# Windowed attention on 8 cores: order of the score columns, and v turned in 16 pieces with rows 8 apart

**Trace summary.** The page is one execution under the profiler, slowest core; times in us unless marked ns, Lnnn a source line. Parts: engine busy times, 40 slices in busy tenths (PEclk is TensorE's granted clock), DMA queues, the critical chain, the costliest instruction groups (busy, mean ns, idle before and its releaser), DMA issues. The chain is left out here.

```text
span 879.0 us, 33213 instructions; the slowest of 8 cores (860.9 to 879.0 us)
## 1 busy us (share of the span) xinstructions
PE 462.5 (53%) x15418; PEld 386.4 (44%) x15418; DVE 431.7 (49%) x479; ACT 369.6 (42%) x402; POOL 315.8 (36%) x185
## 2 busy tenths in 40 slices
PE   0076292929292918182737364655555555555524
PEld 0045172717271717172636353545454545444414
DVE  4758172726373727263545455454645454535320
ACT  1056162626262626253544444353535353535311
POOL 0007161525252525243343434252525252525140
PEclk9997576767687978787877778686868787878757
DMA  9904435352626263625262535252525352525251
GB/s 260 277 3 54 57 46 76 42 77 38 74 44 75 45 72 46 72 43 71 44 73 45 71 45 71 44 71 44 75 47 75 47 66 39 67 40 70 38 79 32
DMA packets 32548, 58.42 MB, mean 66 GB/s; under 512 B 6784, under 2 KB 6784, under 8 KB 32512
## 3 DMA queue, kind: packets, MB, share of 16 engines
q1 hardware_dynamic: 32192, 57.17, 43.9%
q10 hardware_dynamic: 320, 0.79, 0.3%
HBM read 15.47 MB, written 4.72 MB: 23 GB/s over the span
## 5 line engine op out<-in xcount | busy, mean ns | idle before, releaser
L709 PE MATMUL ring<-pt_sb,v_sb 64*64 64x64 f32 x4608 | 103.8, 264 | 328.7 <-PEq L701 324.7
L342 POOL TENSOR_TENSOR s_pos<-s_pos,row_max 128x1024 f32<-128x1024 f32 x72 | 136.9, 1903 | 383.1 <-DVE row_max L527 383.1
L709 PEld LDWEIGHTS ring<-pt_sb,v_sb 64*64 64x64 f32 x4608 | 98.8, 177 | 332.8 <-issue 329.0
L208 ACT ACTIVATE o_sb<-ring 128x1024 f32<-128x1024 f32 x54 | 53.9, 1025 | 354.1 <-PE ring L709 354.0
L208 DVE COPY o_sb<-ring 128x1024 f32<-128x1024 f32 x18 | 22.0, 1224 | 357.9 <-PE ring L709 357.9
L353 POOL TENSOR_TENSOR probs<-e_sb,row_inv 128x1024 f32<-128x1024 f32 x72 | 136.9, 1902 | 107.4 <-DVE row_inv L540 107.4
L651 PE MATMUL ring<-x_f,w_qkv 64*64 64x256 f16 x3456 | 105.8, 277 | 0.0
L651 PEld LDWEIGHTS ring<-x_f,w_qkv 64*64 64x64 f16 x3456 | 95.3, 110 | 17.0 <-issue 8.7
L434 ACT ACTIVATE e_sb<-s_pos 128x1024 f32<-128x1024 f32 x72 | 75.7, 1052 | 48.5 <-POOL s_pos L342 48.5
L514 DVE TENSOR_TENSOR s_pos<-ring,pos_up 128x1024 f32<-128x1024 f32 x72 | 86.9, 1207 | 15.8 <-PE ring L671 15.6
L534 DVE TENSOR_REDUCE row_sum<-e_sb 128x16 f32<-128x1024 f32 x72 | 86.3, 1199 | 6.8 <-ACT e_sb L434 5.1
(11 more groups left out here) (42 smaller groups left out, 280.8 us busy)
## 6 DMA issues: line engine op xcount, KB each, us to landing
v_sb<-v_tok SPq DMA_DIRECT2D x576, 64.0 KB
v_tok<-x_ch SPq DMA_DIRECT2D x18, 512.0 KB, 8.4
x_sb<-x_steps SPq DMA_DIRECT2D x18, 256.0 KB, 13.8
out<-x_sb SPq DMA_DIRECT2D x18, 256.0 KB, 13.9
v_tok<-wkv ACTq DMA_DIRECT2D x2, 256.0 KB, 10.6
v_tok<-wq ACTq DMA_DIRECT2D x2, 128.0 KB, 8.7
pos_raw<-pos SPq DMA_DIRECT2D x2, 128.0 KB, 9.1
w_out<-wo SPq DMA_DIRECT2D x2, 128.0 KB, 7.8
```

The costliest lines, as they stand in the source:

```text
L208: return nc.scalar.activation(to, banks, ACT.Copy) if eng is nc.scalar else nc.vector.tensor_copy(to, banks)
L342: pool.tensor_tensor(s, s, row_max[:, par, :, None].broadcast_to([P, WIN * HEADS, L]), ALU.subtract).then_inc(sub_made, 1)
L709: last = mm(banks_of(use)[w * DH:(w + 1) * DH, e, at:at + L], v_sb[r, w, hp, st, tile, :], pt_sb[r, tile % TURNED, st, w, hp, :], start=Tr ...
```

**Starting point.**

- time, median of 3 runs: 881.75 us (877.22 to 883.26)
- the profiled execution: 880.77 us, span of the slowest core 879.0 us
- spans of the 8 cores: 860.9 to 879.0 us
- busy: PE / DVE / ACT / POOL: 53% / 49% / 42% / 36%
- mean granted TensorE clock: 0.777
- first v piece issued: 68.8 us
- statistics loads at the start: 260 GB/s at a DMA share of 0.9

**Computes.**

```python
def ref(x):                       # x: (4, 192, 192, 64) f32
    x_n = group_norm(x, G=32)     # here over each image's own mean and variance of 2 channels
    x_r = roll(x_n, (-4, -4))
    x_inp = x_r.reshape(nw, 64, 64)              # windows of 64 tokens, 64 channels
    q, k, v = split(x_inp @ Wqkv)                # 8 heads of 64
    sim = einsum('bhid,bhjd->bhij', q * 64**-0.5, k) + pos_emb   # (nw, 8, 64, 64)
    out = einsum('bhij,bhjd->bhid', softmax(sim, -1), v)
    return x + roll(out.reshape(nw, 64, 512) @ Wo + bo, (4, 4))
```

**Modification.** Two things, which need each other. The add of positions reads the scores from PSUM in another column order, so that the columns of `s_pos` (and of all that follows up to the transposed probabilities) are in the order token, slice; the table of positions is reordered to match and kept once for each of the two windows, without a broadcast. The rows of `v_sb` follow the same order: a piece now takes 64 rows of `v_tok` (2 KB each) of one slice and window and writes the 16 rows s, s + 8, s + 16, ... (8 KB each). Before, a piece took 32 rows and wrote 8 neighbouring ones.

```diff
-        pos_up = sb("pos_up", [P, HEADS, L])
+        pos_up = sb("pos_up", [P, WIN, HEADS, L])
...
-        TURN_PIECES = SLICES * EVEN * WIN
+        TURN_PIECES = SLICES * WIN
...
                 for s in range(SLICES):
-                    for e in range(EVEN):
-                        at = e * L + s * UNIT_TOK
-                        for w in range(WIN):
-                            of = (w * EVEN + e) * UNIT_TOK * HPAIRS
-                            sp.dma_start(v_sb[at:at + UNIT_TOK, w].rearrange("p h b a d -> p h (b a d)"),
-                                         v_tok[of:of + UNIT_TOK * HPAIRS, step % 2, s].rearrange(
-                                             "p b a d -> p (b a d)")).then_inc(v_ready, 16)
+                    for w in range(WIN):
+                        sp.dma_start(v_sb[s:P:SLICES, w].rearrange("p h b a d -> p h (b a d)"),
+                                     v_tok[w * L:(w + 1) * L, step % 2, s].rearrange(
+                                         "p b a d -> p (b a d)")).then_inc(v_ready, 16)
...
-            pool.tensor_scalar(pos_up[:, :, :], pos_raw[:, :, :], SIM_UP, None, ALU.mult).then_inc(pos_made, 1)
+            pool.tensor_scalar(pos_up[:, :, :, :], pos_raw[:, None, :, :].broadcast_to([P, WIN, HEADS, L]), SIM_UP, None,
+                               ALU.mult).then_inc(pos_made, 1)
...
-                nc.vector.tensor_tensor(s_pos[:, slot % SOFT].rearrange("p w h j -> p w (h j)"), banks_of(use)[:, :, :],
-                                        pos_up[:, :, :].rearrange("p h j -> p (h j)")[:, None, :].broadcast_to(
-                                            [P, WIN, HEADS * L]), ALU.add).then_inc(free_of(use), 1)
+                nc.vector.tensor_tensor(
+                    s_pos[:, slot % SOFT].rearrange("p w h (t s) -> p (w h) t s", s=SLICES),
+                    banks_of(use)[:, :, :].rearrange("p w (h s t) -> p (w h) t s", h=HEADS, s=SLICES),
+                    pos_up[:, :, :, :].rearrange("p w h (t s) -> p (w h) t s", s=SLICES),
+                    ALU.add).then_inc(free_of(use), 1)
...
-    return grid.transpose(2, 1, 0, 4, 3).reshape(L, HEADS, L)
+    return grid.transpose(2, 1, 0, 3, 4).reshape(L, HEADS, L)
```

**Outcome.** New time over old: 0.6134, so faster.

The kernel takes 540.15 us (median of 4 runs, 537.91 to 547.17) against 880.42 us before; the ratio is 0.6134, with a 95% interval of 0.6104 to 0.6165. The profiled execution took 547.17 us (span 545.4 on core 5); the die of core 5 was slower in it than the other, at a lower granted clock, so spans and clocks are also read on core 0 of the other die, whose span is 536.6 us.

The account below looks back on a forecast made before the run. It took the turn of v as the limit, its loop falling from 45.1 to 26.5 us; at 27 to 28 us a step, 17.5 us saved times 18 is 315, giving 568 us, range 535 to 645.

Parts of the forecast that it names:

- the wait that would go: TensorE's waits for the turned v: 324.7 us in 18 waits of up to 19.9 us, where the change acts.
- the loop that holds a step before: Turn of v: 37.6 us from first issue to products, plus 7.5 to the next turn, a period of 45.1 us.
- the other limit behind it: Rest of a step without the wait: 45.1 - 19.9 = 25.2 us, with VectorE busy 22.2 of them.
- its new read of PSUM: The add, reading PSUM eight columns apart on VectorE: its 1.20 us expected to stay, or possibly double.
- The 640 us it gave for a doubled add: If the add doubles: 4.8 us more a step on VectorE, then the limit, near 640 us in all.
- Its main sum: Whole kernel: 17.5 us saved a step, times 18 is 315, leading to a forecast of 568 us.
- The step that failed: Turn's queue: share 0.53 read as about half of 16 DMA engines working; all 16 double 59 GB/s, 37.6 us become about 19.
- the loop of 26.5 us: Turn loop after the change: 19 us for the turn plus 7.5 from v's arrival to the next turn.
- way to a slower end: Queue rate independent of piece shape, rows 8 apart at 50 GB/s: turn about 42 us, kernel 960; slower by over 1% 0.03.
- A term that was counted and wasn't there: Step taken as 27 to 28 us, as subtractions and exponentials that hid in the wait show again.
- A term that was left out: Rest of the step: only VectorE's busy 22.2 us counted; clock considered only for products after the wait, some 1.4 us back.

**Why the prediction was right about the gain and short of its size.**

**The main cause.** The kernel before was held by the writing side of the DMAs that turn v: a piece wrote 8 neighbouring rows of the destination, at 59 GB/s, so that 2 MiB took 37.6 us and TensorE stood still for 324.7 us in 18 waits. The change makes a piece write 16 rows, 8 apart; the queue then moves 210 GB/s, the turn takes 12.5 us, and the wait is gone. The runs that separate the parts: with the rows 8 apart but the pieces as small and as many as before, the kernel took 632.4 us; with the large pieces but 16 neighbouring rows, 606.6 us; with both, 540.2 us, against 880.4 before. A fixed cost of each piece isn't the cause: 32 pieces took 632.4 us with 8 rows each, and 639.2 us with 16 rows 8 apart and half the bytes of each row, both held by SyncE's issues (20.5 us and more of a turn of 22.3 to 22.6).

**Where it was right.** It named the wait that would go (324.7 us, all in the weighing's first products), the loop that holds a step before (37.6 us for the turn and 7.5 from the arrival of v to the next turn), and the other limit behind it, the 25.2 us of a step that are not this wait. It also expected the add with its new read of PSUM, eight columns apart, to keep its 1.20 us; it took 1.205. (The 640 us it gave for a doubled add does not follow from its figures: 4.8 us in each of 18 steps are 86, and 568 + 86 is 654. Its main sum, 881.75 less 315, is 567, not 568.)

**The step that failed: why the turn was slow, and so by how much it would speed up.** The prediction read a DMA share of 0.53 as half of the DMA engines working all the time, expected all 16 to take part, and so a doubled rate and a turn of 19 us; the loop of 26.5 us that this gives was to be the limit. Half of the engines was a fair reading: 8 neighbouring rows gave a share of 0.53, 16 neighbouring rows 1.07. But those engines were not at their own pace. With the same 32 pieces of 8 rows, only moved 8 apart, the rate was 104 GB/s at a share of 0.28: the same number of written rows, nearly twice the rate, half the share. So they had been held up where they wrote. The two kernels with neighbours give nearly the same figure for each written row, 59 / 8 = 7.4 GB/s and 112 / 16 = 7.0 GB/s; with the rows 8 apart each took 13 GB/s (104 / 8 and 210 / 16). The prediction's way to a slower end, rows 8 apart written less well at 50 GB/s, had this the wrong way round. The changed kernel's 210 GB/s isn't a limit of this kind any more: the share is 0.71, the pieces land 2.5 us after their issue, and 128 KB in each 0.62 us of issuing is 210 GB/s. The turn is 12.5 us, 10 of issues and 2.5 to landing. From the weighing's first products to the next turn it is 6.2 us now (301.79 to 307.95), so the loop that the prediction put at 26.5 us is 18.7 us and no longer holds the step of 23.8.

The Trainium skill, on its page "SBUF — State Buffer", section "Door 1: The DMA port swizzle", says that DMAs reach SBUF through 16 ports, four neighbouring rows sharing one (with the four that lie 32 further on), each good for about 27.2 GB/s. By it the 8 neighbouring rows of a piece before lie on two ports and 16 neighbours on four, an estimate of 54 and 109 GB/s; the traces agree within a tenth, at 59 and 112 a little above it. By its table the 16 rows 8 apart lie on eight ports and the 8 rows 8 apart on four, an estimate of 218 and 109 GB/s, close to the 210 and 104 measured; as the issues alone explain both, no run here shows these figures as a limit. The Trainium skill, on its page "DMA: Bandwidth & Descriptors", section "Why a DMA increments its semaphore by 16 and not by 1", says that a DMA is spread over the largest number of engines up to 16 that divides the outer dimensions of both sides: 8 for the pieces before, 16 for those after. The shares of 0.53 for 8 neighbouring rows and 1.07 for 16 agree.

**A term that was counted and wasn't there.** The prediction gave 27 to 28 us a step, because subtractions and exponentials hidden in the wait would show again. At full clock nothing of that showed: 45.07 - 19.89 of wait is 25.18, less the 1.37 that the products after the wait got back (3.47 to 2.10 us) is 23.81, and the steps took 23.8. The subtraction that ran inside the wait before, 2.2 us after TensorE had stopped at 492.01, now starts at 304.01, right behind the weighing's first products (301.79 to 303.89), and the exponential at 305.95, beside the second ones; before, it ran at 516.97, as the second products began:

```profile
494.17 1.90 POOL L342 TENSOR_TENSOR s_pos<-s_pos,row_max 128x1024 f32<-128x1024 f32 x1 [0.30 <-DVE row_max L527]
...
516.97 1.05 ACT L434 ACTIVATE e_sb<-s_pos 128x1024 f32<-128x1024 f32 x1
```

**A term that was left out.** The prediction looked at VectorE, busy 22.2 us of the step before. TensorE was the fuller engine there, with 24.1 us, or 22.7 without the slow clock behind the wait, and without the wait it is busy for 22.6 of the 23.8 us of a step; so its clock counts. From 100 to 240 us the granted clock was 0.81, between the two levels of 1.2 and 2.4 GHz, with TensorE busy 97% of the time, and a step took 27.0 us; later at 1.00 it took 23.8. Before, the clock was 0.81 in early busy stretches too (125 to 132 us, and 170 to 176 us), but the time went into the wait: an early step took 45.3 us (turns begin at 160.42 and 205.74) and one later on 45.1. This error and the one before it pulled against each other. The mean step went from 44.8 to 25.7 us, 19.2 less where the prediction had 17.5; over the 17 periods that is 28 us, the whole difference between the 568 predicted and the 540 measured. That the forecast came so near owes something to luck: it had a turn of 19 us where 12.5 came, and no low clock.

**What stays open.** That the writes set the 59 GB/s was shown only as far as the reads were left as they were while the writes moved. Other distances than 8, and rows 32 apart, were not tried. What lowers the clock to 0.81 in the first steps was not tried either, and it isn't there on every core: in another execution of the same kernel, of 540.79 us, four cores had a mean granted clock of 0.976 or 0.977 and spans of 515.7 to 521.4 us, the other four 0.921 or 0.922 and 535.5 to 539.0. In the profiled execution the six steps from 97.32 to 257.85 us on core 0 took 160.5 us, where six of 23.8 are 143; the 18 us between lie within the 14 to 23 that separate the two groups of cores. Where the clock was low in the other execution no trace shows.

**What to carry to other kernels.**

When DMAs inside SBUF are slow, look at which rows one of them writes, and not only at how many bytes it has: here moving 8 rows from neighbours to 8 apart took 248 us off at the same size and number of pieces, and writing 16 neighbouring rows in place of 8 took 274 us off. Once the rows are apart, the issues are the next limit, so make each piece as large as the layout allows; a change in the order of columns, done for free by an add that runs anyway, can be what opens that layout. A DMA share of one half was half of the engines taken up here, but not at their speed: divide GB/s by the share (59 / 0.53 = 111 before and 112 / 1.07 = 105 with 16 neighbours, against 210 / 0.71 = 296 after and 104 / 0.28 = 371 with 8 rows apart). A quotient well below another transfer's says that something holds the engines up; here it was the rows they wrote.

**What the runs showed of the hardware that was not expected.**

- Writes of a DMA inside SBUF to neighbouring rows: 7.0 to 7.4 GB/s for each row, at a DMA share of 0.53 with 8 rows and 1.07 with 16; with the rows 8 apart 13 GB/s for each, where the issues are the limit.
- VectorE reads PSUM eight f32 columns apart at the pace of a contiguous read: 1205 ns for 128x1024, against 1207.
- A SyncE issue took 0.71 us for pieces of 32 read and 8 neighbouring written rows, 0.63 to 0.65 us with the 8 rows apart, and 0.62 to 0.64 us for 64 and 16 rows: the cost goes with the number of issues, hardly with the rows in each.
- A granted clock of 0.81 held for some 140 us while TensorE was busy 97% of the time, and then rose to 1.00, with the same steps running.
